# A factorised recommender tower on one core: sixteen fields looked up by one-hot matmuls instead of twelve, seven shared PSUM banks, and engine orders written out as strings

## What was changed

A fourth quad (5) is looked up, so 16 fields are, and 24 are gathered with 96 indirect DMAs. Tables are cut to 128 rows a slice instead of 125 (zero rows fill the end); the tiles are 8, 8, 10 and 10. The first and second bf16 pieces are no longer made by ACT: they are read in place as the upper halves of the float32 words of `table` and `rest`, every other bf16 of the row. The spare bank and the three pairs become seven banks that any step may use, by a written list (`BANKS`). The planner is gone; the orders of PE, DVE and ACT are strings. In `TENSOR_ORDER` i is a spread, l a look-up tile, t a turn, m a map, s a sum, 1 a first-layer step with all its z tiles. The first layer has parts (0, 1), (2, 3), (4) and the tail (5, 6). POOL multiplies seven ops instead of five. Products have a ring of eight, one-hots six, tables three. The ids of the gathers are loaded first and in a contiguous layout; the spreaders shrink to 16 by 16; the first-layer and second-layer weights are loaded behind the last look-up, into memory that the look-ups used.

```diff
-HOT_VOCABS = [1000, 1000, 1250]
-HOT_ROWS = 125
-HOT_AT = [0, 1, 3]
+HOT_VOCABS = [1000, 1000, 1250, 1250]
+HOT_ROWS = P
+HOT_AT = [0, 1, 3, 5]
...
-RING_BANKS = 3
-RING_P = 6
-RING_ONE_HOT = 4
+RING_BANKS = 7
+RING_P = 8
+RING_ONE_HOT = 6
+RING_TABLE = 3
 RING_HOT = 2
-RING_COPY = 2
-POOL_OPS = [78, 82, 86, 90, 94]
-assert all(o % 2 == 0 for o in POOL_OPS)
-
-PARTS = [(0, 1, 2), (3, 4)]
+RING_COPY = 4
+
+PARTS = [(0, 1), (2, 3), (4,)]
 TAIL = (5, 6)
...
+TENSOR_ORDER = ("iilllilllillllllmllllmtmmllllllmlllmslsmstmsllmsmsmllmlssmlsslllmmlsmmsmstmsmmssmsm1mssmstmssm1mm1ms"
+                "smtsm1mssmssmsmmsmtsm1mssm1msssm1mmsm1mssm11msmssmssm11mssmsms")
...
+VECTOR_ORDER = ("ppppppppppppppppppppwpppwwppppwwpwpppwppwpwwpwwpwpwwwpwppwwpwppwwpwwwwwwwwwwwwwwwwwwwwwwwwwwwwwwwwww"
+                "wwwwwwwwwwwwwawwwwawwwwawwwwwawawawwwwaawwwww")
...
+SCALAR_ORDER = "IIIIIIILLLILLzLLz1L1z1Lc1cLzczccccz"
+
+POOL_OPS = [62, 64, 78, 86, 88, 90, 94]
...
+        def first_piece(h):
+
+            halves = table[:, h % RING_TABLE, :width(h)].bitcast(BF16)
+            return halves.rearrange("v (n two) -> v n two", two=2)[:, :, 1]
...
-            sp.dma_start(ids_sb[:], hot_ids).then_inc(hot_ids_loaded, 16)
-            sp.dma_start(idx[:], ids.rearrange("(c p) f -> p c f", p=P)).then_inc(ids_loaded, 16)
-            sp.dma_start(spread_sb[:].rearrange("k f v -> k (f v)"), spreaders).then_inc(spread_loaded, 16)
+            sp.dma_start(idx[:].rearrange("p c f -> p (c f)"), ids).then_inc(ids_loaded, 16)
+            sp.dma_start(ids_sb[:], hot_ids).then_inc(hot_ids_loaded, 16)
             load_table(0)
+            sp.dma_start(spread_sb[:], spreaders).then_inc(spread_loaded, 16)
...
             sp.dma_start(ctx_sb[:], ctx_rows).then_inc(ctx_loaded, 16)
-            load_weights(5)
-            load_weights(6)
+            sp.wait_ge(one_hot_used, FIRST_ONE_HOT[-1])
             sp.dma_start(w1_sb[:], w1.rearrange("k p n -> p k n")).then_inc(mlp_loaded, 16)
...
             def rest_of_first(h):
-                dve.wait_ge(first_done, h + 1)
-                nc.vector.tensor_tensor(rest[:HOT_ROWS, :width(h)], table[:HOT_ROWS, h % RING_HOT, :width(h)],
-                                        pieces[:HOT_ROWS, h % RING_HOT, 0, :width(h)], ALU.subtract).then_inc(rest_done, 1)
+                dve.wait_ge(table_loaded[h], 16)
+                if h >= RING_HOT:
+                    dve.wait_ge(one_hot_used, FIRST_ONE_HOT[h - RING_HOT + 1])
+                nc.vector.tensor_tensor(rest[:, h % RING_HOT, :width(h)], table[:, h % RING_TABLE, :width(h)],
+                                        first_piece(h), ALU.subtract).then_inc(rest_done, 1)
```

More of the change, by code:

```diff
@@ L98, in z_place @@
+BANKS = ("0240624025004620542053105301531531531531530524053153052405310530523052305310523053053502460264024602"
+         "4062402460240320535053106140254103")
+VECTOR_ORDER = ("ppppppppppppppppppppwpppwwppppwwpwpppwppwpwwpwwpwpwwwpwppwwpwppwwpwwwwwwwwwwwwwwwwwwwwwwwwwwwwwwwwww"
+                "wwwwwwwwwwwwwawwwwawwwwawwwwwawawawwwwaawwwww")
+SCALAR_ORDER = "IIIIIIILLLILLzLLz1L1z1Lc1cLzczccccz"
+POOL_OPS = [62, 64, 78, 86, 88, 90, 94]
+COPIED_OPS = []
+SCALAR_ONE_HOTS = []
 def z_place(t):
     return t // ZTILE, t % SLOTS, t % ZTILE // SLOTS
[L103 to L230, removed]
-        kind, what = step
[L232 to L237, removed]
@@ new lines, in in_order @@
+def in_order(letters, queues):
+    order = [queues[letter].pop(0) for letter in letters]
+    assert not any(queues.values())
+    return order
+ALL_COPIED = sorted(POOL_OPS + COPIED_OPS)
+HOT_STEPS = [(h, t) for h in range(len(HOT_AT)) for t in range(HOT_TILES[h])]
+PE_STEPS = in_order(TENSOR_ORDER, {
+    "i": [("spread", h) for h in range(len(HOT_AT))],
+    "l": [("hot", step) for step in HOT_STEPS],
+    "t": [("turn", q) for q in GATHERED_AT],
+    "m": [("map", g) for g in range(len(GROUPS))],
+    "s": [("sum", b) for b in range(NOPS // 2 - 1)],
+    "1": [("layer1", (part, m)) for part in range(len(PARTS)) for m in range(M1)],
+})
@@ new lines @@
+LANDINGS = [HOT_AT[what[0]] if kind == "hot" else what for kind, what in PE_STEPS
+            if kind == "turn" or kind == "hot" and what[1] == 0]
+DVE_STEPS = in_order(VECTOR_ORDER, {
+    "p": [step for h in range(len(HOT_AT)) for step in [("rest", h), ("third", h)]
+          + [("one_hot", (h, t)) for t in range(HOT_TILES[h]) if FIRST_ONE_HOT[h] + t not in SCALAR_ONE_HOTS]],
+    "w": [("weight", o) for o in range(NOPS) if o not in POOL_OPS],
+    "a": [("save1", (part, m)) for part in range(1, len(PARTS)) for m in range(M1)],
+})
@@ new lines, with bank_users @@
+ACT_STEPS = in_order(SCALAR_ORDER, {
+    "I": [("ids16", (h, half)) for h in range(len(HOT_AT)) for half in range(2)],
+    "o": [("one_hot", HOT_STEPS[n]) for n in SCALAR_ONE_HOTS],
+    "L": [("land", q) for q in LANDINGS],
+    "c": [("copy", o) for o in ALL_COPIED],
+    "z": [("save_z", k) for k in range(ZTILES - 1)],
+    "1": [("save1", (0, m)) for m in range(M1)],
+})
+def bank_users():
+    digits = [int(digit) for digit in BANKS]
+    banks, before, last = {}, {}, {}
+    for step in PE_STEPS + [("tail", m) for m in range(M1)]:
+        kind, what = step
+        if kind == "sum" or kind == "hot" and what[1]:
+            continue
+        size = 2 if kind in ("spread", "map") else 1
+        uses = 2 if kind == "spread" else len(OPS_OF[what]) if kind == "map" else 1
+        banks[step] = [digits.pop(0) for _ in range(uses)]
+        own = [(i, bank) for i, low in enumerate(banks[step]) for bank in range(low, low + size)]
+        before[step] = list(dict.fromkeys(last[bank] for _, bank in own if bank in last))
+        for i, bank in own:
+            last[bank] = (step, i)
+    assert not digits
+    return banks, before
@@ L638, in layer1 @@
                 return mm
-            for kind, what in pe_steps:
+            for kind, what in PE_STEPS:
                 if kind == "spread":
```

320 lines of the change are left out of this document (171 added, 149 removed).

## What the kernel has to compute

```python
e = jnp.stack([tbl_0[ids[:, 0]], ..., tbl_39[ids[:, 39]]], axis=1)      # 512 x 40 x 32
vi, vj = e[:, I_IDX, :], e[:, J_IDX, :]                                  # the 780 pairs i < j
z = jnp.einsum('bke,kef,bkf->bk', vi, L0_rec_W, vj)
h = jnp.concatenate([z, dense_ctx], axis=1)                              # 512 x 796
h = jnp.maximum(h @ W_top1 + b_top1, 0.0)                                # 512 x 512
h = jnp.maximum(h @ W_top2 + b_top2, 0.0)                                # 512 x 256
y = h @ W_top3
```

## Where the time went without the edit

| | |
|---|---|
| median of 3 runs | 213.25 us (212.27 to 213.72) |
| the profiled execution: its own time | 213.69 us |
| its span, first to last instruction | 211.8 us |
| busy in the span: PE, DVE, POOL, ACT | 179.5, 143.9, 123.2, 35.0 us |
| mean granted clock of TensorE | 0.984 |
| indirect DMAs, matmul instructions | 112, 1228 |

### Profiler output for the unedited kernel

The page is one execution under the profiler, slowest core; times in us unless marked ns, Lnnn a source line. Parts: engine busy times, 40 slices in busy tenths (PEclk is TensorE's granted clock), DMA queues, the critical chain, the costliest instruction groups (busy, mean ns, idle before and its releaser), DMA issues.

```text
span 211.8 us, 3006 instructions
## 1 busy us (share of the span) xinstructions
PE 179.5 (85%) x1228; PEld 52.0 (25%) x1228; DVE 143.9 (68%) x137; ACT 35.0 (17%) x45; POOL 123.2 (58%) x121
## 2 busy tenths in 40 slices
PE   3228986999898988859869999989988999999895
PEld 1003342342121222121123222232211222223340
DVE  0064899888998999837994877647987667681501
ACT  3083164001001100110002101121003201110321
POOL 3778778777777777777777777777004444400000
PEclk9999999799999999997999999999999999999999
DMA  2759997110110000001100000000000000000000
GB/s 52 220 173 262 260 347 268 62 16 14 15 14 16 12 14 14 16 12 14 14 16 12 14 14 15 13 13 15 3 5 0 0 3 0 0 0 3 0 0 0
DMA packets 7878, 10.28 MB, mean 49 GB/s; under 512 B 2729, under 2 KB 5545, under 8 KB 7865
## 3 DMA queue, kind: packets, MB, share of 16 engines
q1 hardware_dynamic: 4280, 8.25, 13.0%
q0 software_dynamic: 3584, 1.84, 5.7%
HBM read 10.08 MB, written 0.00 MB: 48 GB/s over the span
## 4 chain that ended last, share of the span: by engine, by line
PE 40%; POOL 39%; issue 13%; DVE 4%; DMA 2%; ACT 0%; SPq 0%; DVEq 0%; POOLq 0%
POOL rows L404 38%; PE ring_ps L612 12%; PE spare_ps L636 10%; PE z_ps L629 10%; PE ring_ps L678 3%; DVE prod L352 3%; PE ring_ps L636 2%; DMA rows<-table,idx 1%; POOL prod L352 1%; DMA idx<-ids 1%; PE ring_ps L683 1%; PE spare_ps L594 1%; ACT copied L444 0%; DVE zt L531 0%; DVE y_sb L538 0%
## 5 line engine op out<-in xcount | busy, mean ns | idle before, releaser
L352 DVE TENSOR_TENSOR prod<-ring_ps,emb 128x1024 f32<-128x1024 f32 x95 | 111.8, 1219 | 31.8 <-issue 28.3
L404 POOL DMA_INDIRECT rows<-table,idx x112 | 111.2, 992 | 36.9 <-issue 33.8
L612 PE MATMUL ring_ps<-emb,wall 32*128 32x512 f32 (+1 forms) x400 | 64.4, 654 | 11.8 <-DVE prod L352 9.3
L629 PE MATMUL z_ps<-prod,consts_sb 128*32 128x512 f32 x400 | 53.9, 611 | 1.1 <-DVE prod L352 0.6
L612 PEld LDWEIGHTS ring_ps<-emb,wall 32*128 32x128 f32 (+1 forms) x400 | 18.1, 187 | 53.8 <-DVE prod L352 38.2
L352 POOL TENSOR_TENSOR prod<-copied,emb 128x1024 f32<-128x1024 f32 x5 | 11.8, 2360 | 24.4 <-ACT copied L444 24.4
L636 PE MATMUL spare_ps<-zt,w_sb 128*128 128x512 f32 x44 | 23.9, 637 | 1.1 <-DVE zt L531 0.9
L581 PE MATMUL spare_ps<-one_hot,pieces 125*32 125x512 bf16 x312 | 20.5, 422 | 2.5 <-DVE pieces L489 2.5
L501 DVE TENSOR_SCALAR one_hot<-ids,vocab 125x2048 bf16<-125x2048 f16 x26 | 18.5, 754 | 5.6 <-PE spare_ps L581 5.0
L629 PEld LDWEIGHTS z_ps<-prod,consts_sb 128*32 128x32 f32 x400 | 8.0, 109 | 38.2 <-DVE prod L352 28.0
L437 ACT ACTIVATE emb<-spare_ps 128x512 f32<-128x512 f32 x10 | 5.9, 593 | 54.4 <-PE spare_ps L594 43.8
(11 more groups left out here) (22 smaller groups left out, 41.1 us busy)
## 6 DMA issues: line engine op xcount, KB each, us to landing
rows<-table,idx POOLq DMA_INDIRECT x112, 2.4
w_sb<-w SPq DMA_DIRECT2D x1, 1792.0 KB
table<-hot_table SPq DMA_DIRECT2D x2, 500.0 KB
wall<-w_pairs SPq DMA_DIRECT2D x1, 640.0 KB, 11.4
table<-hot_table SPq DMA_DIRECT2D x1, 625.0 KB
wall<-w_pairs SPq DMA_DIRECT2D x1, 576.0 KB, 10.4
w_sb<-w SPq DMA_DIRECT2D x1, 512.0 KB
wall<-w_pairs SPq DMA_DIRECT2D x1, 512.0 KB
```

Of the source, the lines that this page charges most:

```text
L352: return eng.tensor_tensor(prod[:, o % RING_P].rearrange(shaped, b=BATCH), products.rearrange(shaped, b=BATCH), emb[:, slots:slots + 1, :] ...
L404: nc.gpsimd.indirect_dma_start(rows[:, k, c, r, :], None, tables[f], bass.IndirectOffsetOnAxis(ap=idx[:, c, f:f + 1], axis=0)).then_inc(ga ...
L612: mm = nc.tensor.matmul(ring(o)[:, r % 2 * BATCH:(r % 2 + 1) * BATCH], wall[own, g, :], emb[own, stream, :], start=True, stop=True)
L629: mm = nc.tensor.matmul(z_ps[DIM * g:DIM * (g + 1), :], sel[:, m, :], prod[:, t // 2 % RING_P, t % 2 * BATCH:(t % 2 + 1) * BATCH], start=m ...
```

## On the chip

New time over old: 0.9524, so faster.

The changed kernel takes 202.69 us (median of 4, 202.61 to 203.81) against 213.2 for the kernel before on the same chip: a ratio of 0.9524, 95% interval 0.9477 to 0.9571. The profiled execution took 202.75 us, its span is 200.9 and its mean granted clock 0.983.

The account below looks back on a forecast made before the run. PE's work plus its waits was taken to bound the kernel: turn 4 at 50.9 + work 123.7 + waits 6.9 + tail 20.2 + 1.9 above the span - 0.4 for the profiled run = 203.2 us; range 197.5 to 209.

Parts of the forecast that it names:

- Bounds: Whole kernel: PE's work sets the time, plus what it waits, counted from the transpose of quad 4 (turn 4).
- Gathers: POOL's queue: 1.248 us a gather plus 0.17 per DVE one-hot or subtraction; gather 32 at 47.7, turn 4 at 50.9.
- Rival (a): Gathers late: subtractions and one-hots hold POOL, the two added subtractions 1.29 us each; turn 4 2.2 later, 206 us; chance 0.14.
- The start: Ahead of turn 4: an earlier first look-up gains nothing; PE is ready around 46, 5 us early, and waits.
- PE's work from turn 4 on: Maps, sums, first-layer steps, look-ups and turns between turn 4 and the tail: together 123.7 us, nearly the 123.3 before.
- PE's waits: After turn 4: 4.1 us up to turn 6 plus 1.4 in three loops, 5.5 x 1.26 = 6.9 us instead of 16.5.
- rival (d): DVE's stretch between turn 4 and turn 6 overlaps better than laid out, the 4.1 x 1.26 vanish: 198 us; chance 0.09.
- the covers of 0.5 to 0.9 us at turn 9: PE reaches turn 9 at 133.2, after quad 9 (132.3) and POOL's op 62 (132.7); beyond that each us costs one.
- rival (b): The written order doesn't fit the chip and PE waits 16.5 us as now: 212.8 us; chance 0.12.
- SP's weights: First-layer and second-layer weights, loaded behind the last look-up near 76, take 9 us; first use near 93, so no cost.
- Upper halves: Look-up weight loads in 4-byte steps: nothing taken, as the word is fetched either way; at most 0.87 us a tile.
- Rival (c): Stepped weight loads hold PE in look-ups: 1% slower at 60 ns a stepped load, 229 us at 0.87 a tile; chance 0.07.

Follow-up runs that it names:

- the base: The changed kernel timed again with nothing changed, beside later runs: 203.12 us, ratio 0.9509 to the kernel before.
- the run whose first look-up came 3.0 later: Changed kernel with ACT copying the hot ids seven times instead of once, so the first look-up starts later: 201.31 us, ratio 0.9461.
- the filled run: Changed kernel with 24 transposes of the constant put into PE's wait ahead of turn 4: 202.15 us, ratio 0.9501.
- The first two experiments: Kernel before with the fourth quad looked up, planner and banks kept: 217.81 us; changed kernel with quad 5 gathered again and POOL's five earlier products: 224.31 us.
- the best order here: Changed kernel with other orders of the same work, other bank numbers, seven other POOL products and later copy-out of looked-up quads: 199.72 us, ratio 0.939.

## Review

### Why the prediction was right

*Bounds.* That PE's work plus its waits sets the time, counted from turn 4, is shown by the table above: what moves turn 4 moves the end, also where PE alone is late and the gathers are not. Forecast turn 4 50.9, 150.8 us to the end; measured 50.03 and 150.9.

*Gathers.* The sum of 1.248 a gather and 0.17 for each DVE instruction beside it gave gather 32 at 47.7 and 96 at 129.1; the rows of POOL answer to the earlier trace rows:

```profile
3.04 1.11 POOL L378 DMA_INDIRECT rows<-table,idx  x1 [2.60 <-DMA idx<-ids]
...
47.10 1.37 POOL L378 DMA_INDIRECT rows<-table,idx  x1 [0.30 <-issue]
...
128.83 0.94 POOL L378 DMA_INDIRECT rows<-table,idx  x1 [0.30 <-issue]
129.88 4.70 POOL L314 TENSOR_TENSOR prod<-copied,emb 128x1024 f32<-128x1024 f32 x2
```

Rival (a) is thereby out. But 0.17 is a mean over unlike things, and that the sum came out with it is in part luck. In all thirteen traces, beside DVE's products alone no gather takes more than 0.95 us; beside one-hots without a subtraction the median is 1.02 and the longest 1.50; and each of the 33 gathers over 1.5 us, up to 2.23, runs at the same time as a subtraction. In the changed kernel the gathers ahead of the 32nd lose 3.3 us beside the 8 subtractions and 1.9 beside the 27 one-hots, 0.42 and 0.07 each; in the base's trace, where gather 32 is issued at 48.50 and not 47.10, the subtractions cost 4.6. So what rival (a) feared is the dearer part of the term, and the scatter of turn 4 comes from it. The last subtraction and the gather beside it, in the changed kernel and then in the run whose first look-up came 3.0 later:

```profile
43.25 1.48 DVE L472 TENSOR_TENSOR third<-rest 128x1280 bf16<-128x1280 f32 x1
43.31 2.23 POOL L378 DMA_INDIRECT rows<-table,idx  x1 [0.31 <-issue]
```

```profile
45.36 1.48 DVE L478 TENSOR_TENSOR third<-rest 128x1280 bf16<-128x1280 f32 x1
45.43 2.22 POOL L379 DMA_INDIRECT rows<-table,idx  x1 [0.30 <-issue]
```

The Trainium skill ("GPSIMD Engine Reference", section 1) states that GpSimd shares its SBUF interfaces with VectorE, with contention beside VectorE instructions in a 2-port mode or with two SBUF inputs. For the two inputs the traces agree: a subtraction reads both operands from SBUF, a product reads one of its two from PSUM.

*The start.* PE stood ready at 45.6 (forecast 46) and waited 4.4 us (5). That the start gains nothing is shown by the run whose first look-up came 3.0 us later. Two details were off and lay in the cover: the first spread started at 5.35 and not 3.67, since the spreaders come later in SP's queue, and the first look-up at 9.37 instead of 16.46 in the kernel before, since the table landed at 5.16 instead of 10.87 and no copies by ACT stand behind it.

*PE's work from turn 4 on.* Forecast 123.7; measured 130.74 less 4.0 idle and less some 2.4 for the four groups at half clock (turn 1.09 against 0.66, the map 2.02 against 1.07 by its successor's start, the sum 1.71 against 0.87, a look-up 0.43 against 0.21) = 124.3. Two sums together take 1.85, as 0.99 + 0.86 gave, and not 1.98. This agrees with the drain that the Trainium skill ("TensorEngine Tiling (Array Packing)", Key Properties) ascribes to a change of tiling mode: between two sums there is no such change.

*PE's waits* was the step with the right total from wrong parts; that they add up is luck. Forecast: 5.5 us idle x 1.26 = 6.9. Measured: 4.0 idle and 2.4 of half clock, 6.4. DVE bounds the stretch between turn 4 and 6, as laid out: from its first product behind turn 4 to turn 6 are 30.1 us (53.27 to 83.39), 29.8 in the filled run, forecast 30.0. What was off is the lead from turn 4 to that product, 2.6 in the sum: it is 3.2 with turn and map at half clock and 1.8 with the clock kept. So turn 6 came 33.4 us behind turn 4, and 31.6 in the filled run, where 32.6 was laid out; that it stood at 83.39, forecast 83.5, is turn 4's earlier start making up the difference. PE's idle time there was 2.0, and 2.4 in the filled run, not 4.1: rival (d), that DVE's stretch overlaps better than laid out, was true in part, but its 198 was not reached. The filled run gains little, because the covers of 0.5 to 0.9 us at turn 9 are then gone, as that step said: the filled run waits 0.59 for quad 9 and 0.52 for POOL's product.

*Where the waits went.* The forecast put the gain on look-ups in DVE's loops and on not waiting for quads 6 and 7. The first two experiments show that neither half gains by itself with the orders tried: 217.8 and 224.3 us, both above the 212.8 of rival (b).

*SP's weights.* The slices of the page show 222 and 274 GB/s from 75 to 85 us, the first use stands at 94.4 in the chain, and no wait names them: hidden.

*Upper halves:* the weight loads of the look-ups, by group, mean ns in the last column but one:

```profile
L570 PEld LDWEIGHTS ring_ps<-one_hot,rest 128*32 128x32 bf16 x144 | 4.1, 102 | 3.8 <-issue 1.8
L570 PEld LDWEIGHTS ring_ps<-one_hot,third 128*32 128x32 bf16 x144 | 4.1, 101 | 4.5 <-issue 1.0
L570 PEld LDWEIGHTS ring_ps<-one_hot,table 128*32 128x32 bf16 x144 | 4.0, 100 | 12.4 <-issue 5.6
```

`table` and `rest` are read in steps of 4 bytes, `third` is contiguous: 100, 102, 101 ns. That the word is fetched either way, as the prediction put it, isn't shown; that the step costs no time here is. A tile at full clock takes 0.65 us (forecast 0.67), by the start of one and of the next:

```profile
70.24 0.39 PE L570 MATMUL ring_ps<-one_hot,table 128*32 128x512 bf16 x4
...
70.89 0.39 PE L570 MATMUL ring_ps<-one_hot,table 128*32 128x512 bf16 x4
```

Rival (c) is out.

A slip of the text: "most rows beside one-hots show 1.02", in rival (a), has no row shown; in the kernel before it is 7 of the 15 gathers issued between 24 and 46 us.

Why the run with the later look-up issued gather 32 at 45.43: the 2.2 us gather beside the last subtraction is number 30 in the changed kernel and number 32 in that run, so the long one isn't ahead of it but is it. It ends 0.8 us earlier (47.65 against 48.47), about the 0.9 of turn 4.

What stays open: what the seven banks, the longer rings, the upper halves, the late weights and POOL's two more products give by themselves, as no run changes one of them alone, and whether an order made for three looked-up quads would gain.

### What to carry to other kernels

Find a step that waits for a stream of fixed pace, and count the time from it: with PE busy 69.17 of 70 us late in the run, the end moved with it one to one, and work ahead of it was free up to the length of its wait. Then fill that wait by moving later work forward, which the best order here did (3.4 us between the medians of one batch), and expect the next cover to give out: in one pair of traces a gain of 1.7 us at one turn was 0.4 at the end. Judge an order and the amount of work it arranges together; either half of this change alone, as tried, cost 2 to 5%.
